# Order of the first feature stores and the group table in a graph kernel's setup

## The edit

In SyncE's queue the stores and loads that turn `r_g` and `r_c` move ahead of the first five feature stores, the load of the group table follows those five, and the later stores move by one place or more. In GpSimd's queue, the iotas, the scatter of the group table and the gathers `er` move ahead of block 5 (the sixth). The iotas wait for `start_ready` instead of `row_ready`.

```diff
             sp.dma_start(r_b[0:1, :], start_row_d[1:NP + 1].rearrange("(a p) -> a p", a=1)).then_inc(row_in, 16)
-            for n in range(5):
-                keep_h(n)
             sp.wait_ge(row_ready, 1)
             sp.dma_start(g0_row_d.rearrange("(a p) -> a p", a=1), r_g[0:1, :]).then_inc(row_out, 16)
...
             sp.dma_start(nm4[:, 3, :], start_row_d[0:NP].rearrange("(t p) -> t p", p=P)).then_inc(nm_in, 16)
-            for n in range(5, 6):
+            for n in range(5):
                 keep_h(n)
             sp.wait_ge(scattered, 16 * NT)
             sp.dma_start(gt[:, :, :], group_table.rearrange("(t p) k -> t p k", p=P)).then_inc(table_in, 16)
-            for n in range(6, 7):
-                keep_h(n)
             sp.wait_ge(owner_ready, 1)
...
             sp.dma_start(own_p[:, :], owner_d[0:S].rearrange("(t p) -> t p", p=P)).then_inc(owner_in, 16)
-            for n in range(7, 8):
+            for n in range(5, 6):
                 keep_h(n)
             sp.wait_ge(fence_ready, 1)
...
-            for n in range(8, HPRE):
+            for n in range(6, HPRE):
                 keep_h(n)
...
-            for n in range(6):
+            for n in range(HST):
                 collect(n)
-            pool.wait_ge(row_ready, 1)
+            pool.wait_ge(start_ready, 1)
             iota(gid[:, :], [[P, T]], 1)
...
-            for n in range(6, HPRE):
+            for n in range(HST, HPRE):
                 collect(n)
             pool.wait_ge(tables_ready, 1)
```

## What the kernel has to compute

```python
def _L0_gnn_ref(feat, efeat, W_msg, b_msg, W_attn, b_attn, src, dst):
    ...
    w_m = (efeat @ W_msg + b_msg).reshape(E, in_f, -1)
    w_a = (efeat @ W_attn + b_attn).reshape(E, in_f, -1)
    h_src = feat[src][:, :, None]
    e1 = w_m * h_src
    e2 = w_a * h_src
    seg_max = jax.ops.segment_max(e2, dst, num_segments=N)
    ex = jnp.exp(e2 - seg_max[dst])
    denom = jax.ops.segment_sum(ex, dst, num_segments=N)
    attn = ex / denom[dst]
    ft = jax.ops.segment_sum(e1 * attn, dst, num_segments=N)
    return ft.sum(axis=1)

def reference(x, src, dst, edge_attr_16, ...):
    edge_index = jnp.stack([src, dst])
    x = _layernorm(x + _L0_gnn_ref(x, edge_attr_16, ..., src, dst), axis=-1)
    x = _layernorm(x + _L1_gnn_ref(x, edge_index, ...), axis=-1)
    return x
```

## Where the time went without the edit

| what | value |
|---|---|
| median of 3 runs | 3044.73 us (3043.59 to 3046.52) |
| span of the profiled execution | 3034.3 us |
| DVE busy | 2397.0 us (79%) |
| PE busy | 1998.5 us (66%) |
| GpSimd (POOL) busy | 1190.3 us (39%) |
| first fetch of a tile (L578) starts | 330.81 us |

### One profiled run, no edit

The page is one execution under the profiler, slowest core; times in us unless marked ns, Lnnn a source line. Parts: engine busy times, 40 slices in busy tenths (PEclk is TensorE's granted clock), DMA queues, the critical chain, the costliest instruction groups (busy, mean ns, idle before and its releaser), DMA issues.

```text
span 3034.3 us, 33003 instructions
## 1 busy us (share of the span) xinstructions
PE 1998.5 (66%) x6500; PEld 797.8 (26%) x6501; DVE 2397.0 (79%) x4773; ACT 757.7 (25%) x1167; POOL 1190.3 (39%) x1017
## 2 busy tenths in 40 slices
PE   0000578888888878886668820466629888787797
PEld 0000233333333333332223310122202222222243
DVE  3531799999999999996669969988889998787800
ACT  2211233333333333332223300233300111121212
POOL 4827677777777777765545400000000000000000
PEclk9999999999999999997889965799969999899878
DMA  3334233333333333321211110466500000000000
GB/s 126 136 111 151 46 64 62 63 72 63 63 62 63 70 59 67 63 61 42 48 44 61 58 68 0 132 184 187 182 24 4 1 1 0 0 0 0 0 1 3
DMA packets 198157, 185.25 MB, mean 61 GB/s; under 512 B 142595, under 2 KB 155730, under 8 KB 196939
## 3 DMA queue, kind: packets, MB, share of 16 engines
q1 hardware_dynamic: 156454, 110.06, 13.4%
q0 software_dynamic: 36816, 41.66, 7.4%
q10 hardware_dynamic: 4832, 33.00, 2.7%
HBM read 107.19 MB, written 78.14 MB: 61 GB/s over the span
## 4 chain that ended last, share of the span: by engine, by line
POOL 26%; PE 23%; issue 20%; DVE 13%; DMA 12%; SPq 4%; DVEq 1%; ACT 1%; POOLq 0%; ACTq 0%
POOL h_stage L532 21%; PE quad L789 12%; DMA md<-group_sums 4%; PE quad L827 3%; DMA edge_rows<-h_stage 3%; SPq L370 3%; POOL blk_f L578 2%; DMA h_stage<-in_x,src_ring 2%; DVE mt L1312 2%; PE bank L757 2%; DVE hot_key L1410 2%; DVE em L1240 2%; PE bank L690 1%; PE quad L785 1%; DVE hot_lo L1409 1%
## 5 line engine op out<-in xcount | busy, mean ns | idle before, releaser
L532 POOL DMA_INDIRECT h_stage<-in_x,src_ring x784 | 900.7, 1149 | 260.7 <-issue 234.7
L690 PE MATMUL bank<-em,identf 128*128 128x512 f32 x1776 | 914.5, 619 | 90.1 <-ACT spb L933 88.1
L1240 DVE TENSOR_TENSOR em<-quad,blk_f 128x1024 f32<-128x1024 f32 x444 | 525.2, 1212 | 142.9 <-PE quad L680 96.1
L789 PE MATMUL quad<-hot_key,hot_lo 128*128 128x500 bf16 x1260 | 459.8, 399 | 31.2 <-DVE hot_key L1410 1.3
L1410 DVE TENSOR_SCALAR hot_key<-iota_key,key_s 128x500 bf16<-128x500 f16 x1260 | 428.8, 340 | 0.0
L690 PEld LDWEIGHTS bank<-em,identf 128*128 128x128 f32 x1776 | 320.3, 195 | 348.5 <-issue 248.3
L1409 DVE TENSOR_SCALAR hot_lo<-iota_lo,lo_s 128x128 bf16<-128x128 f16 x1260 | 307.3, 244 | 74.8 <-PE quad L789 74.1
L680 PE MATMUL quad<-wst,eft 100*128 100x512 bf16 x888 | 267.7, 406 | 35.2 <-DVE em L1240 35.1
L922 ACT ACTIVATE em<-em 128x1024 f32<-128x1024 f32 x222 | 231.3, 1055 | 151.4 <-DVE em L1285 144.6
L1248 DVE TENSOR_TENSOR em<-em 128x1024 f32<-128x1024 f32 x222 | 269.0, 1212 | 0.0
L1285 DVE TENSOR_TENSOR em<-em,spb 128x1024 f32<-128x1024 f32 x222 | 260.5, 1211 | 0.0
(11 more groups left out here) (265 smaller groups left out, 1806.1 us busy)
## 6 DMA issues: line engine op xcount, KB each, us to landing
md<-group_sums SPq DMA_DIRECT2D x136, 384.0 KB, 3.0
group_sums<-spb SPq DMA_DIRECT2D x111, 384.0 KB
edge_rows<-rows_f ACTq DMA_DIRECT2D x8, 3222.7 KB
h_stage<-in_x,src_ring POOLq DMA_INDIRECT x784, 2.5
ef_in<-in_edge_attr ACTq DMA_DIRECT2D x8, 781.2 KB
edge_rows<-h_stage SPq DMA_DIRECT2D x97, 64.0 KB, 4.1
fence<-fence_d SPq DMA_DIRECT2D x1, 3840.2 KB, 11.2
blk_f<-edge_rows,est_i POOLq DMA_INDIRECT x97, 3.5
```

Of the source, the lines that this page charges most:

```text
L532: pool.indirect_dma_start(h_stage[:, k, j, :], None, x, bass.IndirectOffsetOnAxis(ap=src_ring[:, c % 2, n % HCH, j:j + 1], axis=0)).then_i ...
L690: mm = pe.matmul(bank[5][:, :], identf[:, :], em[:, b, j, :, :, :].rearrange("p i a o -> p (i a o)"), start=(j == 0), stop=(j == G - 1))
L789: pe.matmul(bank[b % 4][:, 0:CW], hot_lo[:, q, :], hot_key[:, q, :], start=False, stop=False).then_inc(hot_used, 1)
L1240: dve.tensor_tensor(em[:, b, 2 * q:2 * q + 2, :, :, :].rearrange("p j i a o -> p j i (a o)"), quad[:, 2 * q % 4:2 * q % 4 + 2, :].rearrang ...
```

## Expected

The setup was taken to bound the change: GpSimd's first fetch waits until 330.81 us for the tables. Table near 300 us plus DVE's 5.0 and 19.6 puts them near 325, 6 us gained, giving 3039 us, range 3024 to 3048.

## Timing with the edit

Run time went down by 0.61%.

The change makes the kernel faster: 3024.03 us median (3022.87 to 3026.15, 4 runs) against 3044.16 us (3042.41 to 3046.52, 4 runs) before; the ratio is 0.9939, with a 95% interval of 0.9925 to 0.9953, or 18.6 us (14.3 to 22.8); the medians themselves are 20.1 us apart. In the profiled execution after, and in those of all later runs, a launch lasts 1.8 to 2.0 us longer than its span. By that the profiled execution of before, whose own time is not on record, took some 3036 us, 8 us less than the median, and the 10 us between span and launch that are given ahead of the prediction compare two different executions. So spans (3034.3 and 3021.0 us) show less than the launches, and I compare stretches of the traces.

A forecast was written before the change was run, and what follows sets the result against it.

The forecast's parts named there:

- The first term: SyncE's queue: `r_c`, ready at 158.58 us, is stored at once, not after 207; the scatter starts near 180 instead of 216.5.
- The row stores' term: ScalarE's row store of 224.38 us leaves near 200, closing the traffic gap, worth 15 to 20 us; row stores end near 293.
- the next term: SyncE: five feature stores at about 40 us each, three drained by 293; group table lands near 300 instead of 285.71 us.
- The tail: DVE: after the table's arrival, 5.0 us of scans, then 19.6 us of work; tables ready near 325 us.
- One to one: Main loop starts in the same state as before, so a shift of the first fetch counts fully in the time.
- The way that the prediction gave to the other side: Feature stores under contention stretch the row stores; table lands at 313 us, time 3052 us; chance of slower 0.10.

## Afterwards

### Why the prediction was right in direction and too small

The forecast was 3039 us, 6 us less than before, with a range of 3024 to 3048 and a chance of 0.48 for faster; measured were 3024.03 us. The direction was right. The gain was three times the forecast one, and that the time lies within the range, 0.03 us from its end, is luck: two terms of the sum failed in opposite directions.

**The main cause.** Before, the setup ended on two chains of nearly one length. In one, the `er` gathers landed at 310.95 us and 19.9 us went by from there to the first fetch, nearly all of it DVE work. In the other, the owner table, which DVE makes from the group table, was ready at 290.7 us and could be stored only at 314.47 us, since a feature store ahead of it in SyncE's queue waited for block 6. SyncE's timeline before:

```profile
117.86 89.53 SPq L370 DMA_DIRECT2D edge_rows<-h_stage  x5
...
313.19 0.52 SPq L370 DMA_DIRECT2D edge_rows<-h_stage  x1
...
314.47 0.56 SPq L401 DMA_DIRECT2D owner_d<-gs  x1
315.07 0.26 SPq L402 DMA_DIRECT2D owner_d<-minus  x1
316.98 0.32 SPq L404 DMA_DIRECT2D own_p<-owner_d  x1
```

The change brings `er` to 275.06 us and the owner table's store to 272.00, and the first fetch from 330.81 to 314.03, 16.8 us sooner; the launches got 18.6 us shorter (14.3 to 22.8). Both chains have to be shortened. With the change made but `er` gathered late, the first fetch was at 330.76 us and the time that of the kernel before (ratio 1.0004). With `er` gathered ahead of the scatter in the kernel before, the owner table was stored at 312.38 us, the first fetch was at 332.12 and the ratio 0.9999; there the table itself was late too, at 307.33, so that what the feature store alone would hold is read from the trace of before and not from a run. That a late owner table alone keeps the end, whatever delays it, shows with the change made but the idle gap in the DMA traffic closed: the `er` gathers were issued by 262.5 us there, the owner table was stored at 311.44, and the first fetch was at 331.18. Each half of the change by itself made the kernel slower: SyncE's by 22.7 us and GpSimd's by 13.6, because each delays something that the other's old order waits for. With SyncE's half alone the first feature store was late, and GpSimd's sixth block, ahead of the scatter, waited for it. With GpSimd's half alone the sixth block was late, and the feature store ahead of the table's load waited for it.

**The first term held.** The prediction had `r_c` stored at once and the scatter near 180 instead of 216.5 us; they came at 159.67 and 185.66.

**The row stores' term failed.** It had the sixth row store leave near 200 instead of 224.38 us, which would close a gap in the traffic and end the row stores near 293. It left at 222.49. DVE splits the rows ahead of each row store and works in order, and ahead of the sixth of these splits stands its split of the weights, which waited until 213.67 us for a load of 1 KB that took 35.17 us to land among row and feature stores (22.9 before). The prediction's sum has no term for that load. The gap stayed, and the traffic of the row stores still thins out near 306 us by the DMA view in finer slices.

**So the next term failed too, in the other direction, and this is where the size went wrong.** The prediction said that the five feature stores take about 40 us each, that only three of them drain until 293 us, and that the table's load behind them lands near 300. The 40 us were those of the two longest; the five together had held SyncE for 89.53 us before. After the change the row stores in flight ended and the gap came near 207 us, and all five were through SyncE at 213.18: their issue took 44.32 us, the load left at 224.76 us, as soon as the scatter had landed, and DVE used the table at 266.90. What the prediction said of a kernel without a gap (table at 300 us, first fetch at 325) was right within 6 us, though. With the gap closed by another order of DVE's work, the five held SyncE for 124.03 us, the load left at 299.28, the table came at 306.10, the first fetch at 331.18, and the gain was gone (ratio 1.0003). The idle stretch of the DMA engines, which looked like a loss of 15 to 20 us, is what lets the change work.

**The tail failed with it.** The prediction added 5.0 us of scans and 19.6 us of DVE work behind a late table, and nothing for the owner table's way out and back. After the change the work on `er` is over by 283.6 us, before the owner table is back (298.90), and DVE's work behind that takes 9.8 us. The end is now three small transfers one after the other, the owner table out and back and the fence out, of 13.41, 13.09 and 13.27 us. They are slow because the row stores hold the DMA engines: the first of the three took 1.9 us before the change, at 315.07 us, when the row stores were over, and 2.6 us with the change made and each row store issued as two, of 112 and 13 partitions, which use more of the engines, when they were over too. In that run the first fetch came at 283.11 us and the kernel was 39 us faster than before.

So of the scatter's 31 us, 12 are lost ahead of DVE's use of the table, which had landed near 239.8 us but stood behind the splits for the row stores until 266.90, and 2 more behind it. Quicker transfers alone would have gained at most some 8 us, an estimate from this trace: the first fetch also waits for all row stores, whose traffic thins out near 306 us, 8 us ahead of it. No run parts the two.

**One to one.** The shift of the first fetch is the time's, as far as the runs can tell: +23.0, +9.5, -0.1, +0.4, +1.3 and -16.8 us in the first fetch went with +22.7, +13.6, +1.2, +0.9, -0.3 and -18.6 us in the time (SyncE's half alone, GpSimd's half alone, `er` late, the gap closed, `er` early, the change), each with an interval of 3 to 5 us either way. For the spread row stores it was 47.7 us against 39 (33 to 45), and why less came through there stays open. Single profiles scatter by some us: from the first fetch to the last group of stores of the main loop (at 1569.43 and 1558.73 us) it is 1238.6 us before and 1244.7 after.

The way that the prediction gave to the other side, feature stores that stretch the row stores until the table lands at 313 us, did not come about: the last row store was issued at 266.73 us, 1.7 us later than before.

### What to carry to other kernels

Where a stage ends on several chains, write down each one's end before crediting a change with the shift of one: here either of two chains alone kept the end at 331 us, and half of the change was worse than none. An in-order queue has to be read with every entry ahead of the moved one, those of the other engines too, as their waits decide whether an idle gap closes. And where many small transfers stand at 13 us each, ask what holds the DMA engines, before reordering what waits for them.

### What the runs showed of the hardware

- A feature store of 1,024 pieces of 64 bytes was issued in 0.52 us when the last of its kind had left 77 us before, even among row stores (at 290.50 us after the change). One behind another, while row stores were in flight, held SyncE for 37.64 and 40.16 us before; five of them took 124.03 us without a gap, 44.32 with one and 19.03 when the row stores were spread. The start of such a store says little; its duration on the issuing queue shows the pressure.
- While row stores of 125 partitions were in flight, the DMA share was mostly 0.3 of 16 engines and the rate some 135 GB/s; split into 112 and 13 partitions, the share rose to 0.9 and the rate to 371 GB/s in one slice of 10 us. The Trainium skill, "DMA: Bandwidth & Descriptors", section "Why a DMA increments its semaphore by 16 and not by 1", says that a transfer is spread over the largest number of engines up to 16 that divides the slowest dimension of both its sides; for 125 that is 5, 5 of 16 is 0.31, and the trace agrees with its 0.3.
- A load of 1 KB landed 35.17 us after its issue among row and feature stores, and 34.5 us with the gap closed. The same page's section "Queues, rings and completion order" says that each DMA engine takes turns between its queues, a packet at a time; the traces here show that small transfers wait, not in which turns.
